# Both node passes of a graph-attention and expert kernel, from single tiles to pairs of tiles

**Profiler page.** The page is one execution under the profiler, slowest core; times in us unless marked ns, Lnnn a source line. Parts: engine busy times, 40 slices in busy tenths (PEclk is TensorE's granted clock), DMA queues, the critical chain, the costliest instruction groups (busy, mean ns, idle before and its releaser), DMA issues. The chain is left out here.

```text
span 1976.2 us, 43577 instructions
## 1 busy us (share of the span) xinstructions
PE 1408.4 (71%) x10527; PEld 1045.4 (53%) x10527; DVE 1294.7 (66%) x4237; ACT 970.8 (49%) x2886; POOL 1118.4 (57%) x1214
## 2 busy tenths in 40 slices
PE   5637777777767777777777664500845999999997
PEld 4525555555555555555555543400743676666665
DVE  7337776777777777777777755699972554455444
ACT  3656665666566566656665654244781112211221
POOL 1477777777777777777777763288503322332211
PEclk9858888888888887888888877755556999999999
DMA  6344444444444444444444498100587213323300
GB/s 192 117 112 111 110 111 109 109 110 111 110 110 109 110 109 110 110 110 109 109 109 110 108 82 74 52 0 0 143 200 198 82 50 93 105 81 94 100 8 7
DMA packets 157500, 196.72 MB, mean 100 GB/s; under 512 B 80892, under 2 KB 121325, under 8 KB 157241
## 3 DMA queue, kind: packets, MB, share of 16 engines
q0 software_dynamic: 52032, 142.65, 29.8%
q1 hardware_dynamic: 104904, 52.57, 10.7%
q10 hardware_dynamic: 432, 0.26, 0.0%
HBM read 164.27 MB, written 33.90 MB: 100 GB/s over the span
## 5 line engine op out<-in xcount | busy, mean ns | idle before, releaser
L597 POOL DMA_INDIRECT G<-table,ei x888 | 847.5, 954 | 296.7 <-issue 233.8
L733 PE MATMUL bank<-G,oh 128*128 128x264 f32 x1776 | 610.5, 494 | 151.7 <-DVE G L920 147.0
L733 PEld LDWEIGHTS bank<-G,oh 128*128 128x128 f32 x1776 | 402.2, 243 | 251.4 <-issue 163.7
L948 DVE TENSOR_TENSOR acc<-acc,bank 128x264 f32 x444 | 188.9, 426 | 187.8 <-PE bank L733 149.3
L1467 ACT ACTIVATE G<-bank,b1s 128x465 f32<-128x465 f32 (+1 forms) x128 | 85.6, 669 | 384.8 <-PE bank L1440 384.8
L920 DVE TENSOR_TENSOR G<-G,bank 128x1024 f32<-128x1024 f32 x222 | 268.7, 1210 | 0.4 <-ACT bank L618 0.4
L1410 POOL DMA_INDIRECT out<-ohT,etab x64 | 67.7, 1058 | 319.7 <-DVE ohT L1520 312.7
L647 ACT ACTIVATE dist<-iota_n,drel 128x128 bf16<-128x128 f32 x740 | 223.7, 387 | 0.0
L614 ACT COPY scm<-G 128x96 f32<-128x96 f32 x74 | 26.7, 361 | 319.5 <-DMA G<-table,ei 298.8
L631 ACT COPY ohT<-bank 128x768 bf16<-128x768 bf16 x148 | 110.8, 800 | 46.8 <-PE bank L702 44.6
L1485 DVE COPY oh<-bank 128x512 f32<-128x512 f32 x32 | 20.7, 686 | 167.5 <-PE bank L1430 167.4
(11 more groups left out here) (249 smaller groups left out, 2622.0 us busy)
## 6 DMA issues: line engine op xcount, KB each, us to landing
G<-table,ei POOLq DMA_INDIRECT x888
acc<-in_L_ffn_w SPq DMA_DIRECT2D x8, 1024.0 KB, 7.6
ei<-in_ed SPq DMA_DIRECT2D x420, 4.0 KB
table<-hrow SPq DMA_DIRECT2D x49, 132.0 KB, 1.8
rows_d<-acc SPq DMA_DIRECT2D x7, 899.5 KB
rows_d<-x_sb SPq DMA_DIRECT2D x7, 896.0 KB
out<-x_sb SPq DMA_DIRECT2D x6, 896.0 KB
w1f<-in_L_ffn_w SPq DMA_DIRECT2D x4, 1024.0 KB, 5.0
```

The source lines that it names most:

```text
L597: pool.indirect_dma_start(G[:, r, j * ROW:(j + 1) * ROW], None, table, bass.IndirectOffsetOnAxis(ei[:, r, j, 0:1], 0)).then_inc(s_g[r], 16)
L733: mm = pe.matmul(bAG[u % 2][:, 0:ROW], oh[:, r % 2, j, :], G[:, r, j * ROW:(j + 1) * ROW], start=(s == 0), stop=(s == SUB - 1))
L948: dve.tensor_tensor(a, a, bAG[u % 2][:, 0:ROW], ALU.add).then_inc(d_acc, 1)
```

**Starting point.**

| what | value |
|---|---|
| median of 3 runs | 1978.32 us |
| profiled execution: time, span | 1978.12 us, 1976.2 us |
| granted TensorE clock, mean over the span | 0.826 |
| busy, whole span | PE 71%, VectorE 66%, ScalarE 49%, GpSimd 57% |
| edge stage ends; first row statistics joined | 1270 us; 1377.4 us |
| second row statistics joined; first fetch of stage 4 | 1453.0 us; 1499.0 us |
| granted clock at 1293 to 1350, 1412 to 1460, from 1512 us | 0.50, 0.50, 0.99 |
| PE busy at 1293 to 1350, 1412 to 1460 | 0 of 57 us, 40.03 of 48 us |
| DMA share at 1412 to 1460, 1460 to 1512 | 0.88, 0.87 |
| the wait for the last row stores before stage 4 | 17.2 us |
| 16 products of stage 4 (L1440, two records each, at most 512 columns) in the chain of waits at 1544 us | 12.48 us |
| gather of table rows, GpSimd (888) | 847.5 us busy, 954 ns each |

**Task.**

```python
# N=6250 nodes, D=256, E=100000 edges, 8 heads of 32; 8 experts, hidden size 1024
def gat(xn, W, att_src, att_dst, bias, ln_scale, ln_bias):
    h = (xn @ W).reshape(N, H, C)
    alpha = leaky_relu(a_src[src] + a_dst[dst], 0.2)         # a_* = sum over c of h * att_*
    ex = exp(alpha - segment_max(alpha, dst)[dst])
    attn = ex / (segment_sum(ex, dst)[dst] + 1e-16)
    out = segment_sum(h[src] * attn, dst) + bias
    out = elu(out + xn)
    return layernorm(out) * ln_scale + ln_bias

x1 = x + gat(layernorm(x), ...)
t  = layernorm(x1)
logits = t @ gate_w + gate_b                                 # top-1 routing, capacity 1.25*N/8
y  = nan_to_num(expert(idx)(buf) * prob * kept)              # relu(buf@w1+b1)@w2+b2
out = x1 + y
```

**Modification.**

- In stage 1 the normalised rows overwrite x (no separate buffer, no wait for one).
- In the edge stage VectorE adds the bias to the normalised rows: 15 tiles at its start, 34 tiles at two per turn of the four-batch loop.
- First pass, by pairs of tiles: VectorE averages (reciprocals held in PSUM), TensorE adds rows and averages by two identity products into PSUM, ScalarE takes exp(v - 1) from there, and VectorE forms max(min(exp(v - 1), 1), v) in one operation, where v is the sum as it stands in PSUM. That is elu + 1 of v - 1; see the line below on where the 1 comes from. The constant falls out in the layer norm that follows.
- x is loaded a second time into `G`, where GpSimd adds ln_bias; the second pass, by pairs, scales and adds from there, and its logits gather in one PSUM bank.
- The row statistics of the first pass are joined in two halves; loops over tiles are written out.
- The output is no longer stored in stage 3: a copy from the row buffer to the output in HBM is issued in stage 4, ahead of the second expert's weights, and the scatters wait for it.

The bias add of the edge stage is (bias + 1) + row, so v is one more than the sum that the reference takes elu of; `negone` is -1.

```diff
                 def normalise(t):
-                    wait_for(dve, s_xt, t - 3)
-                    dve.tensor_scalar(xn[:, t % 4, :], x_sb[:, t, :], mv[:, t, 0:1], rstd[:, t:t + 1],
+                    dve.tensor_scalar(x_sb[:, t, :], x_sb[:, t, :], mv[:, t, 0:1], rstd[:, t:t + 1],
                                       ALU.subtract, ALU.mult).then_inc(s_xn, 1)
...
+                def with_bias(t):
+                    xt = x_sb[:, bass.ds(t, 1), :].rearrange("p a s -> p (a s)")
+                    dve.scalar_tensor_tensor(xt, bias1[:, :], 1.0, xt, ALU.add, ALU.add)
+                dve.wait_ge(s_bias, 16)
+                for t in range(NSHIFT):
+                    with_bias(t)
+                def shift_bias(t, r, n):
+                    if r % 2 == 0 and not isinstance(t, int):
+                        with_bias(2 * n + (NSHIFT - 2 + r // 2))
...
+                for i, t0 in enumerate(range(0, NB, GT)):
+                    full = min(t0 + GT, NB - 1)
+                    sp.dma_start(xl[:, t0:full, :], x[t0 * P:full * P, :].rearrange("(t p) d -> p t d", p=P)).then_inc(s_xr[i], 16)
...
-                    sp.dma_start(out[t0 * P:full * P, :].rearrange("(t p) d -> p t d", p=P), x_sb[:, t0:full, :]).then_inc(s_xst, 16)
...
-                def add_bias(t, r, n):
-                    pool.tensor_tensor(xb[:, r, :], xr[:, r, :], biasT[:, 0, :], ALU.add).then_inc(r_xb, 1)
-                def add_agg(t, r, n):
-                    pool.tensor_tensor(o2[:, r, :], o1[:, r, :], xb[:, r, :], ALU.add).then_inc(r_o2, 1)
+                for t in range(NB):
+                    pool.wait_ge(s_xr[t // GT], 32 if t // GT == len(s_xr) - 1 else 16)
+                    pool.tensor_tensor(xl[:, t, :], xl[:, t, :], lnb, ALU.add).then_inc(q_xl, 1)
...
+                def exp_o(g):
+                    act.activation(exb[:, g % 3, 0:(b - a) * D], bank[g % 4][:, 0:(b - a) * D], ACT.Exp,
+                                   bias=negone[:, 0:1]).then_inc(r_ex, 1)
...
+                def add(g):
+                    n = (b - a) * D
+                    pe.matmul(bank[g % 4][:, 0:n], ident[:, :], x_sb[:, a:b, :].rearrange("p t d -> p (t d)"), start=True, stop=False)
+                    pe.matmul(bank[g % 4][:, 0:n], ident[:, :], o1[:, g % 3, 0:n], start=False, stop=True).then_inc(r_o2, 1)
...
+                def turn(g):
+                    for t in range(a, b):
+                        for k in range(KD):
+                            mm = pe.transpose(bank[g % 2][:, (t - a) * D + k * P:(t - a) * D + (k + 1) * P],
+                                              acc_t[:, t, k * P:(k + 1) * P], ident[:, :])
...
-                def elu_below(t, r, n):
-                    dve.tensor_scalar(exb[:, r, :], exb[:, r, :], 1.0, -1.0, ALU.min, ALU.add).then_inc(r_e1, 1)
-                def elu(t, r, n):
-                    dve.scalar_tensor_tensor(acc_row(t), o2[:, r, :], 0.0, exb[:, r, :], ALU.max, ALU.add).then_inc(r_v, 1)
+                def elu(g):
+                    dve.scalar_tensor_tensor(acc_t[:, a:b, 0:D], exb[:, g % 3, 0:(b - a) * D].rearrange("p (t d) -> p t d", d=D), 1.0,
+                                             bank[g % 4][:, 0:(b - a) * D].rearrange("p (t d) -> p t d", d=D),
+                                             ALU.min, ALU.max).then_inc(r_v, 1)
...
+                def scale_v(g):
+                    dve.tensor_tensor(gn[:, g % 4, 0:b - a, :], gn[:, g % 4, 0:b - a, :],
+                                      lns.unsqueeze(1).to_broadcast([P, b - a, D]), ALU.mult).then_inc(q_m, 1)
+                def residual(g):
+                    dve.tensor_tensor(acc_t[:, a:b, 0:D], gn[:, g % 4, 0:b - a, :], xl[:, a:b, :], ALU.add).then_inc(q_x1, 1)
...
+                sp.wait_ge(s_xe[0], 16 * MT)
+                sp.dma_start(out, rows_d[0:N, 0:D]).then_inc(s_oc, 16)
                 slots(sp, NI, 4, [(0, load)])
+                sp.wait_ge(s_oc, 16)
...
                 for s in range(NI + FETCH):
+                    if s == FETCH:
+                        pool.wait_ge(s_oc, 16)
```

More of the change, by code:

```diff
@@ L548, in build @@
                 sem2("d_" + n) for n in "tab pre drel mk oh scan lm mk5 c mp al msg sc acc".split())
+            ZT = 7
+            bias1 = sb2("bias1", [P, D])
+            s_bias = sem2("s_bias")
             a_zero = sem2("a_zero")
-            ZT = 7
+            NSHIFT = NB - 2 * ((NBATCH - PH) // PH)
+            assert 0 <= NSHIFT <= NB
             assert NB % ZT == 0 and ROW % 3 == 0
@@ L661, in one_hots_f32 @@
                     act.copy(oh[:, r % 2], ohb[:, r % 2]).then_inc(a_f32, 1)
+                act.dma_start(bias1[:, :], bias.rearrange("(o d) -> o d", o=1).to_broadcast([P, D])).then_inc(s_bias, 16)
                 for t in range(0, NB, ZT):
@@ L986, in build @@
             rs = sb3("rs", [P, NB])
-            xr, xb, o1, o2 = (G[:, i, 0:4 * D].rearrange("p (r d) -> p r d", r=4) for i in range(4))
-            exb, gn, m1, xt2 = (G[:, i, 4 * D:8 * D].rearrange("p (r d) -> p r d", r=4) for i in range(4))
+            negone = sb3("negone", [P, 1])
+            NG = -(-NB // 2)
+            HG = NG // 2
             ohf = oh[:, :, :, :].rearrange("p a b c -> p (a b c)")
-            xs = ohf[:, 2048:2048 + 4 * D].rearrange("p (r d) -> p r d", r=4)
             ohTf = ohT[:, :, :, :].rearrange("p a b c -> p (a b c)")
+            xf3 = x_sb[:, :, :].rearrange("p t d -> p (t d)")
+            Gf = G[:, :, :].rearrange("p a b -> p (a b)")
+            o1 = ohf[:, 0:6 * D].rearrange("p (r d) -> p r d", r=3)
+            exb = ohf[:, 6 * D:12 * D].rearrange("p (r d) -> p r d", r=3)
+            gn = xf3[:, 0:8 * D].rearrange("p (r i d) -> p r i d", r=4, i=2)
+            xt2 = xf3[:, 8 * D:12 * D].rearrange("p (r d) -> p r d", r=2)
+            xl = Gf[:, 0:NB * D].rearrange("p (t d) -> p t d", d=D)
+            xn1 = Gf[:, 0:NB * (D + 1)].rearrange("p (t d) -> p t d", d=D + 1)
+            lns, lnb = (ohTf[:, 2048 + i * D:2048 + (i + 1) * D] for i in range(2))
             NE = NB * NX
@@ L998, in build @@
             L, dl, pe_, eq, used, first, tot, inc = (small(i) for i in range(8))
-            Gf = G[:, :, :].rearrange("p a b -> p (a b)")
-            pos, fp, fe = (Gf[:, i * 512:i * 512 + NE].rearrange("p (t e) -> p t e", e=NX) for i in range(3))
+            pos, fp, fe = (xf3[:, i * 512:i * 512 + NE].rearrange("p (t e) -> p t e", e=NX) for i in range(3))
             o = 3 * 512
-            oh_lo = Gf[:, o:o + NB * P // 2].bitcast(BF16).rearrange("p (t c) -> p t c", c=P)
+            oh_lo = xf3[:, o:o + NB * P // 2].bitcast(BF16).rearrange("p (t c) -> p t c", c=P)
             o += NB * P // 2
-            oh_hi = Gf[:, o:o + NB * NT // 2].bitcast(BF16).rearrange("p (t c) -> p t c", c=NT)
+            oh_hi = xf3[:, o:o + NB * NT // 2].bitcast(BF16).rearrange("p (t c) -> p t c", c=NT)
             o += NB * NT // 2
-            mvt = Gf[:, o:o + NB * NT].bitcast(BF16).rearrange("p (t i c) -> p t i c", i=2, c=NT)
+            mvt = xf3[:, o:o + NB * NT].bitcast(BF16).rearrange("p (t i c) -> p t i c", i=2, c=NT)
             o += NB * NT
-            assert o <= PH * NJ * ROW and NT == P // 2
+            assert o <= NB * D and NT == P // 2 and NB * (D + 1) <= PH * NJ * ROW
             lo_i = sb3("lo_i", [P, NB], I32)
@@ L1019, in build @@
             acc_t = acc[:, :].rearrange("p (t g) -> p t g", g=ROW)
-            NORM_FIRST = 8
+            NORM_FIRST = 5
             GT = 7
@@ L1031, in build @@
             v_var, a_std, a_p = (sem3(n) for n in ("v_var", "a_std", "a_p"))
-            r_xr, r_xb, r_o1, r_o2, r_ex, r_e1, r_v, r_st = (sem3("r_" + n) for n in "xr xb o1 o2 ex e1 v st".split())
-            q_g, q_xb, q_m, q_x1, q_k, q_st = (sem3("q_" + n) for n in "g xb m x1 k st".split())
-            w_n, w_t, w_tc, w_l, w_L, p_cs = (sem3(n) for n in "w_n w_t w_tc w_l w_L p_cs".split())
+            r_den, r_o1, r_o2, r_ex, r_v, r_st = (sem3("r_" + n) for n in "den o1 o2 ex v st".split())
+            q_g, q_xl, q_m, q_x1, q_st = (sem3("q_" + n) for n in "g xl m x1 st".split())
+            w_n, w_t, w_tc, w_l, p_cs = (sem3(n) for n in "w_n w_t w_tc w_l p_cs".split())
+            s_ln = sem3("s_ln")
+            s_xr = [sem3(f"s_xr{i}") for i in range(-(-NB // GT))]
             v_first, p_cum, v_lo, v_hi, p_map, v_prb, s_xst = (
@@ L1038, in build, with pair @@
             v_nmr, v_dl = sem3("v_nmr"), sem3("v_dl")
[L1040 to L1044, removed]
+            def pair(g):
+                return 2 * g, min(NB, 2 * g + 2)
             block = c3.enter_context(nc.Block())
@@ L1049, in _ @@
             def _(sp):
-                for i, a in enumerate((bias, ln_s, ln_b)):
-                    sp.dma_start(biasT[:, i, :], a.rearrange("(o d) -> o d", o=1).to_broadcast([P, D])).then_inc(s_par, 16)
+                for a, dst in ((ln_b, lnb), (ln_s, lns)):
+                    sp.dma_start(dst, a.rearrange("(o d) -> o d", o=1).to_broadcast([P, D])).then_inc(s_ln, 16)
```

(217 more changed lines are left out.)

54 lines of the change are left out of this document (19 added, 35 removed).

**Effect.** New time over old: 0.970, so faster.

The kernel after takes 1919.28 us (median of 4 runs, 1917.07 to 1921.69), the kernel before 1979.24 us (4 runs): ratio 0.970, 95% interval 0.9679 to 0.972. The profiled execution took 1917.07 us, its span is 1915.2 us, and its granted TensorE clock 0.850.

| stretch | before, us | after, us | saved | forecast |
|---|---|---|---|---|
| start to the end of the edge stage | 1270.05 | 1271.41 | -1.4 | -5 |
| first pass, to the end of its last statistic | 107.2 | 63.8 | 43.4 | 44 |
| second pass, the first pass's last join included, to its last gate product | 75.3 | 63.9 | 11.4 | 13 + 2 |
| routing, to the first fetch of stage 4 | 46.4 | 42.2 | 4.2 | 5 |
| first fetch to the first product | 12.2 | 8.4 | 3.8 | 0 |

What follows compares the result with a forecast made beforehand. VectorE was taken to bound the first node pass, within the changed stretch from 1270 to 1499 us. Terms: 44 + 13 + 2 + 5 - 9 = 55 us saved, 1923 us; stated as 1927 for the fill, between 1903 and 1957.

Steps and rivals of the forecast that it cites:

- First pass: First node pass: a pair costs VectorE about 2.15 us, so the pass takes 63 us instead of 107, 44 saved.
- TensorE's sums: First node pass: 512 columns added twice per pair cost TensorE 1.7 us at full clock, hidden behind VectorE.
- The way to end slower: First node pass: TensorE clock 0.5, up to 130 us; with exposed bias adds and copy stall about 1995 us; slower 0.04.
- Second pass: Second node pass: TensorE's transposes and gate products stay, at 1.25 us a tile; about 61 us instead of 74, 13 saved.
- The half joins: Joins of the first pass's row statistics, done in two halves: 2 us saved.
- Fewer stores: Routing, ended by the row stores: 6.4 MB fewer stores before the fetch save 5 us.
- Given back: Bias adds inside and before the edge stage cost 5 us, the late output copy on the weights' queue 4.

**Why the prediction was right.**

The main cause of the 60 us is that VectorE, which sets the pace of the first node pass, needs 0.92 us a tile instead of 2.03, which took that pass from 107.2 to 63.8 us; another 11.4 us came from the second pass. The prediction named both, as 44 and 15 us. Its sum, 55 us, is 6 short of the traces: less was given back than it took off (1.9 us for 9), and 3.8 us came from a fetch that it did not have.

**First pass, forecast 44 us, measured 43.4.** The step that each operation of VectorE would run at the price that it has with GpSimd idle was right, but a pair of tiles, forecast at 2.15 us, took 1.84: the forecast added up durations, most of them of single tiles, and durations overlap a little. Over 25 pairs that is 7.7 us less, and a wait of 7.4 us that the forecast did not have, at the join of the first half's statistics, took nearly as much back. That 43.4 comes so close to 44 is luck. By the starts in the traces a tile lost 0.57 us at the average (0.86 to 0.29), 0.33 at elu (0.63 to 0.30) and the clamp's 0.20: 1.10 x 49 = 54 us, of which 7.4 were given back at the join and about 2 in waits for table loads (below). What runs show of the parts:
- The average waited for GpSimd's adds. Its reciprocals moved to PSUM alone, in the kernel before, took it from 0.94 to 0.41 us, the pass down by 18.7 us and the kernel by 20.6, ratio 0.9894.
- Merging clamp and elu: with the clamp put back a pair takes 2.24 instead of 1.84 us, 10 us over the pass (the pass itself grew by 2.4 us only, partly because the wait at the join did not come).
- Pairing: with single tiles a tile takes 0.98 us, 3 us over the pass. The change is described by its pairs, and they carry least.
- The rest, some 22 us by subtraction, goes with the shorter elu and with GpSimd, which has one add a tile instead of two and none that the loop waits for. No run took it apart, so its cause is argued and not shown. TensorE's sums are not needed for it: with the sum on GpSimd again, one add per pair in the loop, a pair still took 1.85 us.

**Why GpSimd's adds hurt in one kernel and not in another.** In the kernel before VectorE waited, and GpSimd's two adds a tile were busy 79 us of the pass's 107. With the reciprocals of the kernel after put back into SBUF, the average met GpSimd's adds again, but VectorE kept 0.67 us for two tiles and GpSimd's adds stretched from 33.6 to 43.4 us, off the path, for ratio 0.9663. So two SBUF operands beside GpSimd mean that one of the engines waits; which, the traces tell only afterwards. The Trainium skill, SBUF — State Buffer, section "Who interferes with whom", says that a VectorE instruction with two SBUF inputs and a GpSimd instruction that reads SBUF exclude each other for a whole instruction, and that issue order decides who blocks. The traces agree on both counts (0.94 against 0.41 us, and the reversal), but not on how long: the first half's mean waited 7.41 us, about eleven adds, until the last of them. Nor does it always: with the reciprocals back in SBUF the same operation took 0.17 us in the midst of GpSimd's adds, and with the clamp put back 0.19 us, and the four operations behind it 0.63 to 0.76 us, about one add each. What decides between no wait, one add and all of them stays open.

**TensorE's sums, forecast 1.7 us a pair, hidden.** Measured 1.72 us against VectorE's 1.84. The way to end slower, the lower clock in the first pass, did not come: the granted clock was 0.90 there from 1272 to 1305 us, with 512-column products from 1275 us on, where before TensorE had been idle and at 0.50. Its price was right: the first pair, at a granted clock of 0.50, took TensorE 3.58 us (1275.35 to 1278.93), where 3.4 to 4.9 had been forecast; from 1282.6 to 1305 us the clock was 1.00.

**Second pass, forecast 61 us with TensorE as its bound, measured 61.1 from its first transpose to its last gate product (67.6 before).** A pair takes TensorE 2.45 us, without idle time, at a granted clock of 0.50. The forecast took 1.25 us a tile for TensorE's pace in the kernel before once GpSimd had finished; that was misread, the trace has 1.17 (products start at 1448.46 and 1449.63 us), and a tile of a pair now takes 1.23, so the 61 is luck in part. What went is the stretch up to 1412.8 us, in which a tile had taken 1.74 us while GpSimd's adds slowed VectorE; with those adds put back beside this pass, VectorE's scaling and adding took 910 and 1010 ns instead of 677 and 673, and the pass was 8.7 us longer. Another 4.9 us went ahead of the first transpose, which comes 2.8 us after the first pass instead of 7.7.

**The half joins, forecast to save 2 us, cost first.** The mean of the first half is an operation on two SBUF operands in a stretch without another, beside 49 adds of GpSimd; it took 7.41 us. Without the adds it took 0.18, and the first pass was 7.7 us shorter. The square root between exps added about 2 us of waits for table loads. What they then saved is most of the 4.9 us ahead of the second pass, which no longer waits for a join of all its statistics.

**Fewer stores, forecast to save 5 us in the routing.** The step that failed, though 4.2 us were saved. The prediction had the wait for the last row store end this stretch, which is right: SyncE, which waits for it, ends its stage 3.9 us after VectorE's chain of small operations in the kernel before and 4.0 us in the kernel after. But without the 6.4 MB of output stores that wait was hardly shorter, 15.8 us instead of 17.2, and 16.4 to 18.1 us in the other five kernels without them. What it waits for are the normalised rows themselves, another 6.4 MB: the DMA engines were nearly idle before those stores (a share of 0.06 from 1395 to 1405 us), and the last of them still took 15.8 us. Of the 4.2 us, 3.4 come from the join of the second pass's statistics, which ended 2.5 us after the last gate product before and ends 1.0 us ahead of it now; from that join to the first fetch it is 44.0 and 43.2 us.

**The first fetch, not forecast, saved 3.8 us.** Its last part lands in 3.40 us instead of 7.24. In the kernel before, the second expert's weights, 2 MB, are issued at 1500.0 and 1500.5 us, ahead of that part; in the kernel after they wait until the fetch has landed. In all six traces with the weights behind the fetch the last part took 3.4 to 3.8 us, in both with the weights ahead of it 6.8 and 7.2. No run changed this alone.

The chain of waits of the kernel before, and of the kernel after:

```profile
1503.88 7.24 DMA acc<-rows_d,etab
```

```profile
1446.20 3.40 DMA acc<-rows_d,etab
```

**Given back, forecast 9 us, measured 1.9.** With the bias adds in it the edge stage was 1.4 us longer in the two profiled executions, and the late copy of the output added 0.5 us to stage 4, though the fetches behind it waited 34.0 us for it. The 1.4 us are within the spread: on one chip the kernel before, with only its reciprocals moved, ended the edge stage after 1275.6 us, and three kernels with the bias adds ended it after 1274.5 to 1276.4. So no cost of the bias adds is shown.

**What to carry to other kernels.**

Where VectorE and GpSimd share a loop, price each VectorE operation by what it takes with GpSimd idle and look in the timeline for which of the two waits; one operand in PSUM, or an add taken out of the loop, can be worth more than larger tiles. An occasional operation with two SBUF operands beside a long run of GpSimd adds can wait for all of them, as two kernels here did and two did not, so such small joins are safer before or after the run. Fewer bytes on a queue shorten a wait only where the removed stores are what the awaited one stands behind. And a sum that comes out can hide two errors that cancel: check its terms by the starts in the trace, one by one.

**What the runs showed of the hardware that was not expected.**

A VectorE operation of 24 columns waited for a queue of GpSimd's adds to its end, 7.41 us in the kernel after and 9.65 us with single tiles, while an average that met the same adds from their first one took 1.14 us instead of 0.67 and soon kept its pace, and in two further kernels the operation of 24 columns itself took 0.17 and 0.19 us beside the adds. And TensorE, without any idle time over the 50 us from 1345 to 1395 us, with transposes of 128 columns and gate products of 8, stayed at a granted clock of 0.50, while products of 512 columns in the first pass ran at 0.90.
